# Attention over all chunks: high and low parts of queries and keys in the rows of the contraction, spread by DMA through DRAM

## The edit

Keys and queries of a chunk are split in high and low parts in dense tiles `K` and `Q`, written to DRAM, and read back by 16 DMAs (keys) and 8 DMAs (queries, none before) into `Kd` and `Qd`, whose 128 rows hold four products of parts (low by low too) for four heads of depth 8. Scores of one batch item are then four matmuls of 128 columns, one for each group of four heads, each complete by itself. The queries of chunk n+2 are projected at pair 3 of chunk n. Keys and queries of chunks 0 and 1 are projected within the stage before, and those of chunk 0 are spread there; `first_k` and `first_q` share room with tensors of that stage. The layout of transposes and of the weighing follows the new order of heads; the amount of both stays. The masked attention of the fifth stage keeps the old form. SyncE issues a chunk's C load, write and reads in one order.

```diff
             keys.load(sp, keys_w)
+            for n in range(2):
+                keys.write_k(sp, n)
+            for n in range(2):
+                keys.write_q(sp, n)
+            sp.wait_ge(keys.first_zeroed, 1)
+            keys.read_k(sp, 0, keys.first_k)
+            sp.wait_ge(keys.first_zeroed, 2)
+            keys.read_q(sp, 0, keys.first_q)
...
-                    keys.fill_q(pool)
+                    keys.zero(pool, keys.first_k, keys.first_zeroed)
+            pool.wait_ge(conv_ready, 2 * CHUNKS)
+            keys.zero(pool, keys.first_q, keys.first_zeroed)
...
+                if n in KEYS_AT:
+                    pe.wait_ge(y_log_ready, n)
+                    pe.wait_ge(keys.weights, 16 * keys.loads)
+                    keys.project_k(pe, mean_ps[:], KEYS_AT.index(n), KEYS_AT.index(n))
+                if n in QUERIES_AT:
+                    pe.wait_ge(y_log_ready, n)
+                    pe.wait_ge(normed, QUERIES_AT.index(n) + 1)
+                    keys.project_q(pe, g, mean_ps[:], QUERIES_AT.index(n))
...
-                if not later:
-                    pe.wait_ge(y_log_ready, LAST)
-                    keys.project_q(pe, g, mean_ps[:], 0)
...
-            act.wait_ge(keys.q_zeroed, 1)
-            keys.copy_q(act, keys.Qbd, mean_ps, 0)
...
-                if not later:
-                    keys.high_k(dve, conv_ps[:, 0], 0, 0)
-                    keys.low_k(dve, conv_ps[:, 0], 0, 0)
...
+                if n in KEYS_AT:
+                    keys.high_k(dve, mean_ps[:], KEYS_AT.index(n))
+                    keys.low_k(dve, mean_ps[:], KEYS_AT.index(n))
+                if n in QUERIES_AT:
+                    keys.high_q(dve, mean_ps[:], QUERIES_AT.index(n))
+                    keys.low_q(dve, mean_ps[:], QUERIES_AT.index(n))
...
-            keys.high_k(dve, conv_ps[:, 1], 1, 1)
-            keys.low_k(dve, conv_ps[:, 1], 1, 1)
-            keys.heads(dve, ident)
-            keys.low_q(dve, keys.Qbd, mean_ps, 0)
-
             dve.wait_ge(y_ready, CHUNKS)
...
+class PartKeys(FirstKeys):
+
+
+    GROUPS = 4
+    Q_PARTS, K_PARTS = (1, 0, 1, 0), (1, 1, 0, 0)
+
...
+    def spread_keys(self, sb, name):
+        return sb("Kd" + name, [P, self.GROUPS, 2, W], F32R)
+
+    def spread_queries(self, sb, name):
+        return sb("Qd" + name, [P, self.GROUPS, 2 * W], F32R)
...
+    def zero(self, pool, spread, zeroed):
+        pool.memset(spread[:].bitcast(F32), 0.0).then_inc(zeroed, 1)
+
+
+    def k_spread_count(self, n):
+        return 16 * 4 * len(self.K_PARTS) * (n // 2 + 1)
+
+    def q_spread_count(self, n):
+        return 16 * 2 * len(self.Q_PARTS) * (n // 2 + 1)
+
+    def write_k(self, sp, n):
+        sp.wait_ge(self.k_copied, n + 1)
+        if n > 1:
+            sp.wait_ge(self.k_spread[n % 2], self.k_spread_count(n - 2))
+        sp.dma_start(self.k_dram[n % 2].rearrange("k p t -> p k t"), self.K[:].bitcast(F32)).then_inc(self.k_written, 16)
+
+    def write_q(self, sp, n):
+        sp.wait_ge(self.q_copied, n + 1)
+        if n > 1:
+            sp.wait_ge(self.q_spread[n % 2], self.q_spread_count(n - 2))
...
+
+    def read_k(self, sp, n, Kd):
+
+        sp.wait_ge(self.k_written, 16 * (n + 1))
+        for p, part in enumerate(self.K_PARTS):
+            by_head = self.k_dram[n % 2][part].rearrange("(g h d) t -> h d g t", g=self.GROUPS, d=DH)
+            for h in range(4):
+                at = (p * 4 + h) * DH
+                sp.dma_start(Kd[at:at + DH, :, h % 2].bitcast(F32), by_head[h]).then_inc(self.k_spread[n % 2], 16)
+
+    def read_q(self, sp, n, Qd):
+        sp.wait_ge(self.q_written, 16 * (n + 1))
+        for p, part in enumerate(self.Q_PARTS):
+            by_pair = self.q_dram[n % 2][part].rearrange("(g a r) t -> a r g t", g=self.GROUPS, a=2)
+            for a in range(2):
+                at = (p * 2 + a) * 2 * DH
+                sp.dma_start(Qd[at:at + 2 * DH, :, a * W:(a + 1) * W].bitcast(F32), by_pair[a]).then_inc(self.q_spread[n % 2], 16)
+
...
+    def project_q(self, pe, g, bank, n):
+
+        pe.matmul(bank.rearrange("p (s b) -> p s b", b=BC), self.w_qkvo[:, 0], chunk_of(g, n).rearrange("p (b s) -> p s b", s=S),
+                  start=True, stop=True).then_inc(self.q_ready, 1)
+
+    def copy_k(self, act, bank, n):
+        act.wait_ge(self.k_ready, n + 1)
+        act.wait_ge(self.k_written, 16 * n)
+        act.activation(self.K[:, 1], bank, ACT.Identity, bias=self.bias[:, 1:2]).then_inc(self.k_high, 1)
+
+    def copy_q(self, act, bank, n):
+        act.wait_ge(self.q_ready, n + 1)
+        act.wait_ge(self.q_written, 16 * n)
+        act.activation(self.Q[:, 1], bank, ACT.Identity, bias=self.bias[:, 0:1]).then_inc(self.q_high, 1)
...
+    def low_k(self, dve, bank, n):
+        dve.wait_ge(self.k_high, n + 1)
+        dve.scalar_tensor_tensor(self.K[:, 0], bank, self.bias[:, 1:2], self.K[:, 1].bitcast(F32), ALU.add, ALU.subtract).then_inc(self.k_copied, 1)
+
+    def low_q(self, dve, bank, n):
+        dve.wait_ge(self.q_high, n + 1)
+        dve.scalar_tensor_tensor(self.Q[:, 0], bank, self.bias[:, 0:1], self.Q[:, 1].bitcast(F32), ALU.add, ALU.subtract).then_inc(self.q_copied, 1)
+
...
+        @block.sync
+        def _(sp):
+            sp.wait_ge(spread_zeroed, 1)
+            keys.read_k(sp, 1, Kd[1])
+            sp.wait_ge(spread_zeroed, 2)
+            keys.read_q(sp, 1, Qd[1])
+            router.load(sp, router_w)
+            for n in range(CHUNKS - 2):
+                sp.wait_ge(v_ready[1], n + 1)
+                sp.dma_start(C[:, n % 2], w["ctxT"][:, (n + 2) * W:(n + 3) * W]).then_inc(c_loaded[n % 2], 16)
+                keys.write_k(sp, n + 2)
+                keys.read_k(sp, n + 2, Kd[n % 2])
+                keys.write_q(sp, n + 2)
+                keys.read_q(sp, n + 2, Qd[n % 2])
+
+        @block.gpsimd
+        def _(pool):
+            keys.zero(pool, Kd[1], spread_zeroed)
+            keys.zero(pool, Qd[1], spread_zeroed)
+            router.fill(pool)
+            pool.wait_ge(norm.x_ready, norm.count(0))
+            router.split_x(pool, g)
+
+        @block.tensor
+        def _(pe):
+            def scores(u, pr, n):
+                if pr == 0:
+                    pe.wait_ge(q_spread[u], keys.q_spread_count(n))
+                    pe.wait_ge(k_spread[u], keys.k_spread_count(n))
+                if inside(n, -1) or pr:
+                    pe.wait_ge(e_ready, n * PAIRS + pr)
+                for b in range(2):
+                    tokens = slice((2 * pr + b) * S, (2 * pr + b + 1) * S)
+                    for gr in range(keys.GROUPS):
+                        mm = pe.matmul(s_ps[:, b, gr * P:(gr + 1) * P], Qd[u][:, gr, 2 * pr + b::BC], Kd[u][:, gr, :, tokens], start=True, stop=True)
+                mm.then_inc(s_ready, 1)
+
...
+                if pr == 2 and inside(n, 2):
+                    pe.wait_ge(v_copied[0], n * 4 + 8)
+                    keys.project_k(pe, z1[:], n + 2, u)
...
+                if pr == 3 and inside(n, 2):
+                    pe.wait_ge(k_copied, n + 3)
+                    keys.project_q(pe, g, z1[:], n + 2)
```

More of the change, by code:

```diff
@@ L9 @@
+import math
 from contextlib import ExitStack
@@ L184, in parts @@
             return sb(name + "_low", shape, F32R), sb(name + "_high", shape, F32R)
-        gate, h, c, sq = sb("gate", [P, 2, W]), sb("h", [P, 2, W]), sb("c", [P, 2, W]), sb("sq", [P, 2, W])
+        h, c, sq = sb("h", [P, 2, W]), sb("c", [P, 2, W]), sb("sq", [P, 2, W])
+        keys.room_at(keys.first_q_at, tag)
+        gate = keys.in_room("gate", [P, 2, W])
+        conv_w = [keys.in_room("conv_w_" + part, [P, 2, TAPS, P], F32R) for part in ("low", "high")]
+        w_cproj, scaled_fc, fc_whole, out_whole = (keys.in_room(name, [P, 2, D]) for name in ("w_cproj", "scaled_fc", "fc_whole", "out_whole"))
         w_taps, in_sq = c, sq[:].rearrange("p m (a w) -> p (m a) w", w=INNER)
@@ L190, in conv_mlp_stage @@
         w_gate, w_out = in_sq[:, 2], in_sq[:, 3]
-        cols, w_cproj = sb("cols", [P, 9]), sb("w_cproj", [P, 2, D])
-        conv_w, gate_w = parts("conv_w", [P, 2, TAPS, P]), parts("gate_w", [P, INNER])
-        scaled_fc, fc_whole, out_whole = sb("scaled_fc", [P, 2, D]), sb("fc_whole", [P, 2, D]), sb("out_whole", [P, 2, D])
+        cols = sb("cols", [P, 9])
+        gate_w = parts("gate_w", [P, INNER])
         fc_w, out_w = parts("fc_w", [P, 2, D]), parts("out_w", [P, 2, D])
@@ L224, in conv_mlp_stage @@
             sem("squares_ready"), sem("y_var_ready"), sem("y_log_ready"), sem("rstd_ready"), sem("normed"))
-        coming.raw_room(ctx)
+        keys.room_at(keys.first_k_at, tag)
+        coming.raw = keys.in_room("raw_experts", [P, 2, coming.count * INNER])
         path.stage(sb)
@@ L228, in conv_mlp_stage @@
         LAST = CHUNKS - 1
+        KEYS_AT, QUERIES_AT = (2, 3), (4, 5)
         def chunks(body):
@@ L326, in mean @@
                     pe.wait_ge(y_log_ready, n - 1)
+                if n - 1 in KEYS_AT:
+                    pe.wait_ge(keys.k_copied, KEYS_AT.index(n - 1) + 1)
```

(228 more changed lines are left out.)

42 lines of the change are left out of this document (added).

## What the kernel has to compute

```python
q = _split_heads(Q @ Wq + bq)      # Q, K: 16 heads of depth 8
k = _split_heads(K @ Wk + bk)      # K, V from ctx_1024
v = _split_heads(V @ Wv + bv)
scores = jnp.einsum('bhqd,bhkd->bhqk', q, k) / jnp.sqrt(8.0)
probs = jax.nn.softmax(scores, axis=-1)
attn = jnp.einsum('bhqk,bhkd->bhqd', probs, v)
x = _layernorm(x + attn.transpose(0, 2, 1, 3).reshape(B, S, 128) @ Wo + bo)
```

## Where the time went without the edit

| | us |
|---|---|
| median of 3 runs | 686.89 (686.21 to 686.89) |
| profiled execution, span of its slowest core | 689.4 |
| PE busy / DVE busy / ACT busy / POOL busy | 568.6 / 398.4 / 333.1 / 217.9 |
| attention over all chunks, first scores to last turn | 139.2 to 325.8 |

### One profiled run, no edit

One profiled execution on the slowest core, in us unless ns is written; L12 is line 12 of the kernel. 1 busy time (PEld: TensorE's weight loads), 2 busy tenths in 40 slices (PEclk: granted clock), 3 DMA queues, 4 the chain that ended last, 5 costly groups with the idle time before them and its releaser, 6 DMA issues. The chain is left out here.

```text
span 689.4 us, 12403 instructions; the slowest of 8 cores (679.7 to 689.4 us)
## 1 busy us (share of the span) xinstructions
PE 568.6 (82%) x5104; PEld 403.0 (58%) x5104; DVE 398.4 (58%) x722; ACT 333.1 (48%) x563; POOL 217.9 (32%) x179
## 2 busy tenths in 40 slices
PE   6899999678889898899787777777676596787996
PEld 3677777356667666677554353344255483464884
DVE  2655554695766767673688745588655412424354
ACT  3467776725666666755343427100033413455664
POOL 1437768350000000000133223586721002351643
PEclk9999999978999999999699998698966956757999
DMA  8900000011211122100000005000000000200000
GB/s 225 288 0 2 0 1 0 1 29 25 48 31 35 35 40 47 29 5 1 1 0 1 1 3 181 0 0 1 2 3 5 4 2 5 76 1 1 0 1 15
DMA packets 22951, 19.78 MB, mean 29 GB/s; under 512 B 18224, under 2 KB 20016, under 8 KB 22000
## 3 DMA queue, kind: packets, MB, share of 16 engines
q1 hardware_dynamic: 22896, 19.00, 10.8%
HBM read 15.06 MB, written 0.26 MB: 22 GB/s over the span
## 5 line engine op out<-in xcount | busy, mean ns | idle before, releaser
L825 PE MATMUL s_s_ps<-s_Kbd,s_Qbd 128*128 128x512 f32 x216 | 65.8, 444 | 17.2 <-DVE s_E L1012 7.9
L946 ACT ACTIVATE s_E<-s_E 128x1024 f32<-128x1024 f32 x36 | 38.1, 1059 | 81.3 <-DVE s_E L1012 81.3
L1246 POOL TENSOR_TENSOR s_h<-s_u,s_a 128x512 f32<-128x512 f32 x16 | 20.1, 1276 | 161.8 <-ACT s_u L1215 161.8
L1010 DVE TENSOR_REDUCE s_top<-s_s_ps 128x16 f32<-128x1024 f32 x36 | 44.0, 1223 | 36.9 <-PE s_s_ps L825 23.1
L825 PEld LDWEIGHTS s_s_ps<-s_Kbd,s_Qbd 128*128 128x128 f32 x216 | 41.8, 208 | 30.7 <-issue 21.3
L848 PEld LDWEIGHTS s_o_ps<-s_Vbd,s_PT 128*64 128x64 f32 x1152 | 39.4, 146 | 18.4 <-ACT s_PT L973 15.7
L848 PE MATMUL s_o_ps<-s_Vbd,s_PT 128*64 128x18 f32 x1152 | 42.9, 218 | 4.4 <-ACT s_PT L973 4.2
L1012 DVE TENSOR_TENSOR s_E<-s_s_ps,s_top 128x1024 f32<-128x1024 f32 x36 | 44.1, 1224 | 1.2
L2051 PE MATMUL s_banks<-s_PT,s_same 128*128 128x512 f32 (+8 forms) x60 | 30.4, 649 | 17.0 <-DVE s_PT L2284 17.0
L837 PE MATMUL s_t_ps<-ident,s_E 128*128 128x128 f32 x288 | 42.8, 296 | 0.0
L973 ACT COPY s_PT<-s_t_ps 128x512 f32<-128x512 f32 x72 | 38.5, 585 | 6.5 <-PE s_t_ps L837 6.3
(11 more groups left out here) (454 smaller groups left out, 1427.8 us busy)
## 6 DMA issues: line engine op xcount, KB each, us to landing
s_Kbd<-s_K SPq DMA_DIRECT2D x112, 32.0 KB
s_C<-in_ctxT SPq DMA_DIRECT2D x9, 256.0 KB, 3.2
others<-in_xT SPq DMA_DIRECT2D x1, 1792.0 KB, 13.5
s_raw_experts<-in_s_gate SPq DMA_DIRECT2D x1, 1280.0 KB, 9.5
s_raw_experts<-in_s_up SPq DMA_DIRECT2D x1, 1280.0 KB, 12.1
s_raw_experts<-in_s_down SPq DMA_DIRECT2D x1, 1280.0 KB, 5.9
s_w_down<-in_s_down SPq DMA_DIRECT2D x1, 1024.0 KB, 10.0
s_raw_experts<-in_s_gate SPq DMA_DIRECT2D x1, 1024.0 KB, 12.0
```

What stands on the lines that cost most here:

```text
L825: mm = pe.matmul(s_ps[:, b], Qbd[u][:, q, at], Kbd[:, u, k, at], start=(q == 0), stop=(q == k == 1 and not masked))
L946: act.activation(E[:, pr % 2], E[:, pr % 2], ACT.Exp, scale=DH ** -0.5).then_inc(exp_ready, 1)
L1010: dve.tensor_reduce(top[:, e], s, AX_X, ALU.max).then_inc(top_ready, 1)
```

## Forecast, written ahead of the run

The prediction took the loop of writes and reads through DRAM to bound the attention: six chunks 6 us longer, 36 us, less about 10 us at the start, net 26 us slower, 713 us, range 694 to 735.

## On the chip

The edit cost 16.7% of the run time.

| | before | after |
|---|---|---|
| median, us | 686.89 | 803.68 (800.6 to 806.1) |
| ratio of the times | | 1.167, 95% interval 1.163 to 1.171 |
| profiled execution, span of its slowest core | 689.4 | 804.2 |
| attention over all chunks, first scores to last turn | 139.2 to 325.8 | 155.3 to 440.9 |

A forecast was written before the change was run, and what follows sets the result against it.

The forecast's parts named there:

- the loop through DRAM: Attention over all chunks: a chunk's writes, issues, reads and landings, one behind the other, hold the stage at about 28 us a chunk.
- two steps: Score matmuls 0.8 to 0.9 us less a pair; start of the attention over all chunks giving back about 10 us.
- The period of a chunk: Attention over all chunks: about 28 us a chunk, 6 us more than now, 36 us over six chunks.
- the issues: SyncE's 16 and 8 issues of reads in a chunk's loop: 0.5 us each, 12 us together.
- the write of the keys: First 512 KB write to DRAM in a chunk's loop: 4 us with its issue.
- The write of the queries: Second 512 KB write to DRAM in a chunk's loop, after 16 issues: 4 us with its issue.
- The last landing: End of a chunk's loop, landing after the last 8 issues: 2 us.
- From scores to copied keys: Start of a chunk's loop, before the first write: some 6 us, the matmuls being shorter.
- The score matmuls: Attention over all chunks: eight weight loads take 0.8 us, 0.8 to 0.9 us less a pair, some 28 us if nothing else held.
- The clock: Granted clock in the attention over all chunks: no change named, no time counted for it.
- The start of the stage: Chunk 0 spread ahead, chunk 1 scored at about 153 us: about 10 us given back.
- The way to the other side: Issues at most 0.43 us, writes under 2.5 us: period about 22 us, time near 675 us; chance of faster 0.12.

## Looking back

### Why the prediction had the direction and missed the size

The prediction said slower by 26 us, 713 us, with 735 us as its upper bound. It was slower by 117 us. The main cause of the outcome is the one it named, the loop through DRAM: without the writes and reads of keys and queries for chunks 2 to 7 the kernel took 737.6 us instead of 803.7 us, 66 us less, and 48 us of them belong to the second trip, that of the queries (755.6 us with only the queries left out). The sizes around it failed, and two steps had the wrong sign. Of the 91 us by which the forecast fell short, 46 lie in the period of the six chunks (7.7 us each), 35 at the start of the stage and 9 in the last chunk.

- **The period of a chunk.** The prediction added up a loop from the scores of a chunk to the landing of the reads. Forecast 28 us, measured 35.7 us, before 22.2 us. Of its terms the issues (24 in 11 us, 12 forecast) and the write of the keys (2.7 us, 4 forecast) were right or high. The write of the queries was forecast at 4 us as if the DMA engines were free; it took 6.8 us in the chunk shown, the shortest of six, and up to 9.6 us in others, as it stands behind 1 MB of reads that keep the DMA engines busy for less than half of the time and move 74 to 85 GB/s. With the same reads into 16 rows instead of 8 it took 3.6 us, the period fell to 31.8 us and the kernel to 771.1 us. The last landing was forecast at 2 us and took 6.0 us (from 287.1 to 293.1 us), with the DMA share near 1 at 140 GB/s and a 256 KB load of the context issued right behind these reads. From scores to copied keys it took 7.7 us, 6 forecast; TensorE comes out of its wait at 1.2 GHz (a grant of 0.50 from 258.9 to 266.6 us).
- **The score matmuls.** The step that a third of the columns makes them 0.8 to 0.9 us a pair shorter had the wrong sign, as its 0.8 us for the eight weight loads of a pair was less than half of what they take. Eight weight loads of every eighth column take 1.99 us, where the six before took 1.23 us. Read from neighbouring columns they take 0.97 us. In the kernel without later trips, with no DMA in the way, this alone did not ruin the period: 23.0 us at full clock.
- **The clock.** The prediction put it at nothing, without a reason. In the stage the mean grant fell from 0.96 to 0.66 (0.99 to 0.69 from chunk 1 to chunk 7). It falls not only behind the waits. In the kernel without later trips, which no DMA holds there, it was 0.75, and a chunk took 23.0 us at full clock and 28.1 us at 0.72. Reading that kernel's query columns side by side made each pair's scores 1 us shorter and the kernel no faster, 748.4 us after 737.6 us; adding four wide matmuls a pair, whose result nobody reads, brought it to 722.5 us at a grant of 0.99, 15 us less than the kernel without later trips, with more columns to work through. TensorE's saved columns were thus paid back by the clock. The last chunk, which waits for no trip, took 38.5 us at 0.63, and 29.6 us at 1.00 before the change.
- **The start of the stage.** Forecast 10 us gained, measured 25 us lost: the scores of chunk 1 start at 188.4 us instead of 163.4 us. The prediction counted on chunk 0 being spread ahead. The reads of its keys are issued only when GpSimd has zeroed their tile, at 131.3 us, and those of its queries behind them at 138.7 us; the 2 MB of the two keep the first scores waiting until 155.3 us, 16 us later than before (149.4 us with the reads of keys into 16 rows). Then the three small loads of the router, issued behind the 2 MB of chunk 1, hold VectorE for 14.0 us; with these loads first the kernel took 793.1 us. Chunk 0 also ran at a grant of 0.50 throughout (155.3 to 188.4 us), where it was 0.78 before the change (139.2 to 163.4 us).
- **The way to the other side**, writes that land in under 2.5 us and issues of 0.43 us, nearly came true for the keys (2.7 us, 0.45 us) and did not help: it left out that the second write queues behind the reads.

These parts do not add up as independent ones, as the waits also lower the clock behind them (a grant of 0.50 from 258.9 us and from 293.0 us on, behind two of them). As a path they do: 803.7 us as changed, 737.6 us without the later trips, 722.5 us with query columns side by side and the wide matmuls as well, so at full clock from chunk 1 on. Of the 35.6 us that remain above 686.9 us, 26.6 lie at the start, where the scores of chunk 1 come at 190.0 us instead of 163.4 us, and 5 in six periods of 23.0 us instead of 22.1 us; some 4 us are not placed.

### What to carry to other kernels

When a change lets data go out and come back for every chunk, write down the loop from the matmul that frees the tile to the one that needs it, with every transfer behind those already queued, and compare the sum with the present period; two trips one behind the other cost more than their bytes (48 us for the second, 18 us for the first when it is alone). Fewer columns are no gain for their own sake: look at the stride of the stationary operand, and at what the thinner stream does to the granted clock. Issue small loads that something waits for ahead of large ones.

### What the runs showed of the hardware

- A weight load of 128 fp32r columns that lie 32 bytes apart takes 0.25 us in a row of them, at either level of the clock (1.98 us for eight at 258.9 us, where TensorE had just stood idle, and 1.99 us at 278.8 us at full clock); from neighbouring columns it takes 0.12 us (0.97 us for eight) at full clock.
- The granted clock fell towards 1.2 GHz (0.58) in a stretch in which TensorE's records fill 21.00 of 21.00 us, most of them transposes and matmuls of 18 and 128 columns, and no engine waited for a DMA; with four matmuls of 512 columns more a pair it was 0.99 from chunk 1 to chunk 7.
- Reads from DRAM of 2 KB runs went at 74 to 85 GB/s into 8 rows a DMA and, the same bytes, at 102 to 124 GB/s into 16 rows, while 16 of them were being issued in 7 to 9 us; the reads of the queries into 16 rows, with a 256 KB load behind them, went at 138 GB/s and a DMA share of 0.95. The write of a dense tile went at 194 GB/s with a share of 0.50. Why reads need so much more of the engines was not tried.
